# Two V buffers, a reordered load queue and interleaved low parts in a complex attention tower

**Profiler page.** One profiled execution on the slowest core, in us unless ns is written; L12 is line 12 of the kernel. 1 busy time (PEld: TensorE's weight loads), 2 busy tenths in 40 slices (PEclk: granted clock), 3 DMA queues, 4 the chain that ended last, 5 costly groups with the idle time before them and its releaser, 6 DMA issues.

```text
span 3256.6 us, 37011 instructions
## 1 busy us (share of the span) xinstructions
PE 2930.6 (90%) x12768; PEld 2375.9 (73%) x12768; DVE 1405.3 (43%) x1650; ACT 959.3 (29%) x1550; POOL 1365.1 (42%) x1280
## 2 busy tenths in 40 slices
PE   8989999989998989899998897898773698989998
PEld 6878887878887778688777686777662577766676
DVE  0130121121021665412276456678765486755615
ACT  3253213243312234310224230033220334334224
POOL 7545426545525037161206456026766244444200
PEclk9999999999999999999999998999886899999999
DMA  8768757767756775764876676567753855554221
GB/s 263 242 191 247 228 177 252 244 199 240 231 185 214 233 225 172 218 197 149 266 215 204 196 237 199 168 213 242 225 189 99 258 178 188 191 156 141 75 83 48
DMA packets 467302, 641.37 MB, mean 197 GB/s; under 512 B 42049, under 2 KB 199745, under 8 KB 466626
## 3 DMA queue, kind: packets, MB, share of 16 engines
q1 hardware_dynamic: 357824, 442.08, 44.1%
q10 hardware_dynamic: 108290, 197.11, 18.4%
q0 software_dynamic: 1024, 0.07, 0.1%
HBM read 462.39 MB, written 176.72 MB: 196 GB/s over the span
## 4 chain that ended last, share of the span: by engine, by line
PE 51%; POOL 19%; DMA 11%; issue 9%; DVE 5%; SPq 3%; ACT 2%; POOLq 0%; ACTq 0%; DVEq 0%
PE ps L1341 16%; PE ps L1342 16%; PE ps L1343 16%; POOL pv L752 7%; POOL pv L756 5%; DMA vv<-qkv_scratch 4%; POOL ao L758 3%; DMA raw<-enc_w 2%; DMA w_lo<-late_lo_scratch 2%; DMA qk<-qkv_scratch 1%; SPq L353 1%; POOL w_lo L711 1%; POOL strength L785 1%; POOL a_lo L711 1%; PE ps L1538 1%
## 5 line engine op out<-in xcount | busy, mean ns | idle before, releaser
L930 ACT ACTIVATE w_hi<-raw 128x512 fp32r<-128x512 f32 x780 | 485.0, 630 | 1523.0 <-PE ps L1343 1132.3
L1341 PE MATMUL ps<-a_hi,w_hi 128*128 128x512 f32 x1456 | 590.7, 406 | 113.5 <-ACT w_hi L930 61.8
L1341 PE MATMUL ps<-w_hi,a_hi 128*128 128x512 f32 x1568 | 618.3, 394 | 38.5 <-DMA w_lo<-enc_lo_scratch 13.5
L1342 PE MATMUL ps<-w_lo,a_hi 128*128 128x512 f32 x1568 | 614.7, 392 | 0.0
L1343 PE MATMUL ps<-w_hi,a_lo 128*128 128x512 f32 x1568 | 614.6, 392 | 0.0
L1342 PE MATMUL ps<-a_lo,w_hi 128*128 128x512 f32 x1456 | 578.4, 397 | 0.0
L1343 PE MATMUL ps<-a_hi,w_lo 128*128 128x512 f32 x1456 | 577.9, 397 | 0.0
L711 POOL TENSOR_TENSOR w_lo<-raw,w_hi 128x512 fp32r<-128x512 f32 x312 | 405.0, 1299 | 384.2 <-ACT w_hi L930 382.2
L1341 PEld LDWEIGHTS ps<-a_hi,w_hi 128*128 128x128 f32 x1456 | 281.1, 193 | 182.0 <-issue 96.7
L1341 PEld LDWEIGHTS ps<-w_hi,a_hi 128*128 128x128 f32 x1568 | 297.0, 189 | 112.2 <-issue 27.9
L752 POOL TENSOR_TENSOR pv<-sm,vv 128x512 f32<-128x512 f32 x128 | 147.0, 1148 | 476.6 <-DVE sm L1777 362.6
(11 more groups left out here) (169 smaller groups left out, 3330.1 us busy)
## 6 DMA issues: line engine op xcount, KB each, us to landing
raw<-enc_w SPq DMA_DIRECT2D x560, 256.0 KB, 3.5
enc_lo_scratch<-w_lo SPq DMA_DIRECT2D x280, 256.0 KB, 3.6
w_lo<-enc_lo_scratch ACTq DMA_DIRECT2D x280, 256.0 KB, 3.0
qkv_scratch<-stage ACTq DMA_DIRECT2D x192, 256.0 KB, 2.6
w_lo<-late_lo_scratch ACTq DMA_DIRECT2D x184, 256.0 KB, 3.4
qk<-qkv_scratch SPq DMA_DIRECT2D x160, 256.0 KB, 5.9
raw<-xs SPq DMA_DIRECT2D x96, 256.0 KB, 3.8
late_lo_scratch<-pre_lo SPq DMA_DIRECT2D x72, 256.0 KB, 3.4
```

Of the source, the lines that this page charges most:

```text
L930: act.activation(dst, raw[:, j, 0:width], ACT.Identity).then_inc(hi_done, 1)
L1341: pe.matmul(out, lh, rh, start=start, stop=False)
L1342: pe.matmul(out, lh, rl, start=False, stop=False)
```

**Old kernel.**

| what | value |
|---|---|
| median of 3 runs (lowest to highest) | 3255.14 us (3250.4 to 3258.64) |
| the profiled execution, its own time / its span | 3258.4 us / 3256.6 us |
| TensorE matmul busy (PE) | 2930.6 us, 90% |
| DVE busy | 1405.3 us, 43% |
| GpSimd busy (POOL) | 1365.1 us, 42% |
| ScalarE busy (ACT) | 959.3 us, 29% |
| mean granted TensorE clock | 0.954 |
| PE busy from 2300 to 2400 us | 73.25 of 100 us, granted clock 0.88 |
| PE busy from 2400 to 2500 us | 56.38 of 100 us, granted clock 0.79 |
| PE busy from 2500 to 2600 us | 56.91 of 100 us, granted clock 0.77 |
| the late weights `wts` written (L1784, 4 times) | 2179.7 us the first, 2444.7 us the last |
| SyncE's queue waiting at the output stores (L381), 1750 to 2600 us | 272.8 us in 16 waits |

**Task.**

```python
h = gelu(layernorm(x @ W1.T + b1)); s = (h @ W2.T + b2).reshape(B, N, D)   # sr, si; B=1024, N=4, D=512
qr, kr, vr = heads(sr @ Wq_r.T + bq_r), heads(sr @ Wk_r.T + bk_r), heads(sr @ Wv_r.T + bv_r)   # the same for i
ar = einsum(qr, kr) + einsum(qi, ki)
ai = einsum(qi, kr) - einsum(qr, ki)
w = softmax(sqrt(ar**2 + ai**2 + 1e-8) * HD**-0.5)
out_r, out_i = einsum(w, vr), einsum(w, vi)
attn_r, attn_i = out_r @ Wo_r.T + bo_r, out_i @ Wo_i.T + bo_i
R = einsum(attn_r, int_Wr) - einsum(attn_i, int_Wi)
I = einsum(attn_r, int_Wi) + einsum(attn_i, int_Wr)
...                                     # phases, sums over pairs, a measured amplitude z
y = relu(relu(concat(z, x) @ W_top1 + b1) @ W_top2 + b2) @ W_top3
```

**Change tried.**

1. In encoder steps 2 and 3, the places of output stores, V loads and Q and K loads in SyncE's queue move between the quads.
2. Late attention on GpSimd gets a second V buffer (`vv_b`) and a second output buffer (`ao_b`), used in turn; their loads and stores get new places in the queue.
3. The first late loads of Q and K: group 0 of tile 0 goes to `qk`, group 1 to the `vv` and `ao` buffers, group 3 to `qk2`. Sums and differences of Q and K overwrite part 0 in place of filling a third part.
4. The low parts of the first four dense quads are made between the rows of GpSimd's last late group.
5. In the last stream ScalarE does the softmax functions ahead of the last quad's high parts.

```diff
--- before.py
+++ after.py
@@ -75,7 +75,7 @@
 
 
 OWN = [(0, 3), (1, 3), (2, 3), (3, 3), (3, 2)]
-POOL_GROUPS = [3, 3, 3, 2]
+POOL_VALUES = 11
 R_AHEAD = {2: range(0, 6), 3: range(6, 8)}
 
 SET0_MIX, SET1_MIX = 12 * N, 16 * N + 4
@@ -151,6 +151,8 @@
         vv2 = [place(f"vv2_{i}", [P, 2, N, P], F32, s0 + (24 + 20 * i) * KB) for i in range(2)]
         ao2 = [place(f"ao2_{i}", [P, 2, N, P], F32, s0 + (28 + 20 * i) * KB) for i in range(2)]
         qk2 = place("qk2", [P, 2, 3, N, P], F32, s0 + 32 * KB)
+        vv_b = place("vv_b", [P, 2, N, P], F32, s0 + 52 * KB)
+        ao_b = place("ao_b", [P, 2, N, P], F32, s0 + 56 * KB)
         sup = place("sup", [P, BT, 2, D], F32, s0 + 24 * KB)
         rl = place("rl", [P, 2, 2, N, 256], F32, s0 + 40 * KB)
         uu = place("uu", [P, 2, N, 256], F32, s0 + 56 * KB)
@@ -254,6 +256,8 @@
         qk2_loaded = sem("qk2_loaded")
         r_loaded = [sem(f"r_loaded{c}") for c in range(3)]
         r_products, r_scored = sem("r_products"), sem("r_scored")
+        qk_b_loaded = sem("qk_b_loaded")
+        v_b_loaded, ao_b_stored = sem("v_b_loaded"), sem("ao_b_stored")
         products = sem("products")
         scored = sem("scored")
         weights_done = sem("weights_done")
@@ -355,10 +359,18 @@
 
             def mix_qk(tile, g):
 
-                if tile == 0 and g < 3:
-                    item_qk(2, 0, g, BT)
-                else:
-                    item_qk(2, tile, g, tile + BT, (qk, qk2)[g % 2], (qk_loaded, qk2_loaded)[g % 2], 2)
+                item_qk(2, tile, g, tile + BT, (qk, qk2)[g % 2], (qk_loaded, qk2_loaded)[g % 2], 2)
+
+            def first_qk():
+
+                sp.wait_ge(r_products, 2 * BT * G)
+                for w in range(2):
+                    for c in range(2):
+                        sp.dma_start(qk[:, w, c, :, :], heads_of(qkv[2 + c, w, :, 0], 0)).then_inc(qk_loaded, 16)
+                sp.wait_ge(ao_stored, BT * G * 32 + 32)
+                for w, buffer in enumerate((vv, ao)):
+                    for c in range(2):
+                        sp.dma_start(buffer[:, c, :, :], heads_of(qkv[2 + c, w, :, 0], 1)).then_inc(qk_b_loaded, 16)
 
             def r_qk(i):
 
@@ -489,30 +501,30 @@
                     item_qk(0, it, g, it)
                 quads_to(14)
                 out_v(i0, 0, i0, 1)
-                quads_to(15)
+                quads_to(17)
                 out_v(i0, 1, i0, 2)
-                quads_to(17)
+                quads_to(19)
+                item_qk(0, i1, 2, i1)
+                quads_to(20)
                 out_v(i0, 2, i0, 3)
-                quads_to(19)
-                out_v(i0, 3, i1, 0)
-                item_qk(0, i1, 2, i1)
                 quads_to(21)
                 item_qk(0, i1, 3, i1)
-                quads_to(24)
+                quads_to(23)
+                out_v(i0, 3, i1, 0)
+                quads_to(25)
                 r_loads(0, 3)
                 quads_to(27)
                 out_v(i1, 0, i1, 1)
                 quads_to(28)
-                r_loads(3, 5)
-                quads_to(29)
+                r_loads(3, 6)
+                quads_to(30)
+                r_loads(6, 9)
                 out_v(i1, 1, i1, 2)
-                r_loads(5, 8)
-                quads_to(30)
+                r_loads(9, 12)
+                quads_to(31)
                 out_v(i1, 2, i1, 3)
-                r_loads(8, 12)
-                quads_to(31)
+                r_loads(12, 16)
                 item_out(0, i1, 3, i1 * G + 3)
-                r_loads(12, 16)
 
 
             def mix_quads(half, n, qs, first=0, last=RING):
@@ -580,66 +592,74 @@
 
 
 
+            def late_v(tile, g):
+                buffer, loaded = ((vv, v_loaded), (vv_b, v_b_loaded))[(3 * tile + g) % 2]
+                for c in range(2):
+                    sp.dma_start(buffer[:, c, :, :], heads_of(qkv[2 + c, 2, :, tile], g)).then_inc(loaded, 16)
+
             def late_out(tile, g):
-                item_out(1, tile, g, BT * G + 3 * tile + g)
+                buffer, stored_ = ((ao, ao_stored), (ao_b, ao_b_stored))[(3 * tile + g) % 2]
+                sp.wait_ge(pv_step, (BT * G + 3 * tile + g) * 24 + 27)
+                for c in range(2):
+                    sp.dma_start(heads_of(att[1, c, :, tile], g), buffer[:, c, :, :]).then_inc(stored_, 16)
 
             def mix_stream(n):
                 last = n == N - 1
                 mix_quads(0, n, (1,))
                 if n:
                     store_ri(0, n - 1)
+                    late_out(n - 1, 0)
+                    late_v(n - 1, 2)
                 mix_quads(0, n, (2,))
                 if not last:
                     mix_qk(n + 1, 0)
+                mix_quads(0, n, (3,))
                 if n:
                     late_out(n - 1, 1)
-                    item_v(2, n - 1, 2)
-                mix_quads(0, n, (3,))
+                    late_v(n, 0)
                 if not last:
                     mix_qk(n + 1, 1)
-                if n:
-                    late_out(n - 1, 2)
-                    item_v(2, n, 0)
                 if n == 1:
                     own_v(0)
                     own_v(1)
                 if not last:
                     mix_quads(0, n + 1, (0,))
-                    mix_qk(n + 1, 2)
                 else:
                     dense_quads(0, 0, 1)
-                late_out(n, 0)
-                item_v(2, n, 1)
+                if n:
+                    late_out(n - 1, 2)
+                    late_v(n, 1)
                 if not last:
+                    mix_qk(n + 1, 2)
                     mix_qk(n + 1, 3)
 
             mix_quads(0, 0, (0,))
 
             LAST_UNITS = 16 * (STEPS - 1) * 3 * N
             sp.wait_ge(stored[0], LAST_UNITS + 16 * 2 * N + 16)
-            sp.wait_ge(r_products, 2 * BT * G)
-            for g in range(3):
-                mix_qk(0, g)
+            first_qk()
+            item_qk(2, 0, 2, BT, back=2)
             for b in range(BT):
                 sp.wait_ge(stored[b], 16 * STEPS * 3 * N + 16)
-            item_v(2, 0, 0)
             mix_qk(0, 3)
+            late_v(0, 0)
+            late_v(0, 1)
             for n in range(N):
                 mix_stream(n)
 
             own_out(0)
             own_v(2)
+            late_out(BT - 1, 0)
             dense_quads(0, 1, 2)
             store_ri(0, N - 1)
             own_out(1)
             own_v(3)
             dense_quads(0, 2, 4)
-            late_out(BT - 1, 1)
-            dense_quads(0, 4, 5)
             own_out(2)
             own_v(4)
-            dense_quads(0, 5, 6)
+            dense_quads(0, 4, 6)
             own_out(3)
+            late_out(BT - 1, 1)
             dense_quads(0, 6, 8)
             own_out(4)
 
@@ -737,29 +757,43 @@
                 for k in range(KX):
                     low(c0 + 2 * k, 2 * k % RING, a_hi[:, k, :], a_lo[:, k, :])
 
-            def value(it, g, r, k=None, weights=sm[:, 4]):
+            def value(it, g, r):
 
 
                 c, n = r // N, r % N
-                k = it * G + g if k is None else k
+                k = it * G + g
                 if r == 0:
                     pool.wait_ge(weights_done, it + 1)
                     pool.wait_ge(v_loaded, k * 32 + 32)
                     pool.wait_ge(ao_stored, k * 32 + 32)
+                value_row(k, r, sm[:, 4, N * g + n], vv, ao)
+
+            def late_value(tile, g, r):
+
+                j, n = 3 * tile + g, r % N
+                if r == 0:
+                    pool.wait_ge(weights_done, tile + BT + 1)
+                    if j % 2:
+                        pool.wait_ge(v_b_loaded, 32 * (j // 2) + 32)
+                        if j > 1:
+                            pool.wait_ge(ao_b_stored, 32 * (j // 2))
+                    else:
+                        pool.wait_ge(v_loaded, 32 * (BT * G + j // 2) + 32)
+                        pool.wait_ge(ao_stored, 32 * (BT * G + j // 2) + 32)
+                value_row(BT * G + j, r, wts[:, tile, N * g + n], (vv, vv_b)[j % 2], (ao, ao_b)[j % 2])
+
+            def value_row(k, r, weights, v, out):
+                c, n = r // N, r % N
                 done = Count(pv_step, k * 24 + 3 * r)
 
                 pool.wait_ge(pv_step, done.now + 3)
                 pool.tensor_tensor(pv[:, :].rearrange("p (a d) -> p a d", d=HD),
-                                   weights[:, N * g + n, :, None].broadcast_to([P, 8, HD]),
-                                   vv[:, c].rearrange("p m (h d) -> p (m h) d", d=HD), ALU.mult).then_inc(pv_step, 1)
+                                   weights[:, :, None].broadcast_to([P, 8, HD]),
+                                   v[:, c].rearrange("p m (h d) -> p (m h) d", d=HD), ALU.mult).then_inc(pv_step, 1)
                 pool.wait_ge(pv_step, done.next() + 3)
                 pool.tensor_tensor(pv2[:, :], pv[:, 0:2 * P], pv[:, 2 * P:4 * P], ALU.add).then_inc(pv_step, 1)
                 pool.wait_ge(pv_step, done.next() + 3)
```

(52 more changed lines are left out.)

**Estimate beforehand.** The prediction took TensorE, missing weights, to bound the last two encoder steps and GpSimd the first mixer half. Its terms, 37 + 10 + 10 + 13 - 15 = 55 us, gave 3200 us, range 3168 to 3242.

**After the run.** Run time went down by 3.7%.

The kernel after takes 3137.76 us, median of 4 runs (3127.18 to 3140.9), against 3256.11 us beside it (3250.4 to 3258.64). The ratio is 0.9633, 95% interval 0.9607 to 0.9659.

What follows compares the result with a forecast made beforehand.

Steps and rivals of the forecast that it cites:

- the encoder term: Last two encoder steps: a third of TensorE's 39.1 us of waits for weights goes, 13 us.
- the streams of the first mixer half: First mixer half: weight loads no longer held behind outputs save a third of TensorE's 32.8 us of weight waits, 10 us.
- the earlier dense product: End of first mixer half: low parts set between GpSimd's values let TensorE start its dense product some 37 us earlier.
- the store of the last output: Dense product: last late output's store no longer sits behind dense quads, freeing the last dense chunk's loads, about 10 us.
- contention: DMA and DVE, which has its own values to do in the dense stretch: a loss of 15 us.
- The 26.4 us for a group: First mixer half: GpSimd's time per group; two such groups must follow the last tile's weights, ready at 2444.7 us.
- the waits for V and the low parts: GpSimd's late groups: 74.3 us in ten V waits go, not all gained; low parts start at about 2475 us.
- The way in which it could have ended slower: SyncE's queue: waiting for all sixteen early outputs before first late loads delays every weight 15 us or more, about 3270 us.
- the queue as the cause: Encoder steps and streams: SyncE's queue holds weight loads behind GpSimd's outputs, causing part of TensorE's waits for weights.

**Why the direction was right and the size was half.**

**The main cause.** The change made the kernel 3.7% faster (ratio 0.9633), where 55 us or 1.7% had been forecast, because it removes two costs that lie one behind the other. In the last two encoder steps SyncE's queue, which loads the weights, stood at stores of attention outputs that GpSimd hadn't finished; with the new order of that queue alone, put into the kernel before, the time fell from 3249.49 to 3197.17 us, 52.6 us by the ratio. In the first mixer half GpSimd waited 74.3 us in ten waits for its next V. The second buffers took that away: a kernel with both of them and the queue's order of before in the streams takes the same 0.9632 of before, and with single V and output buffers it is 42.6 us slower. The low parts between the last values bring the dense product forward: made after all the values, they cost 18.5 us. All of the change but the encoder order is worth 59.1 us.

**Where it failed: the encoder term.** The prediction took a third of the 39.1 us in which TensorE waited for high parts of weights, 13 us. The order alone brought four times that. The whole forecast missed by 64 us (55 and 119.5 us), and 40 us of it are this term. Three things were wrong in the step, and the runs show each.

1. The third. At three places, near 1310, 1840 and 1970 us, TensorE stalled because the queue stood for a store. These stalls didn't shrink with the later stores but went: from 1300 to 1350 us TensorE ran 155 matmuls before and 217 after, from 1950 to 2000 us 145 and 223. Two of the stalls, 12.5 and 12.3 us, make 24.7 of the 39.1 us; with the order alone 15.5 us of the 39.1 us are left.
2. The name of the wait. At the third place and just behind it TensorE's waits are put down to DVE (12.7 us for `s_lo`, the low parts of an input, and 7.5 us for `stage`, the additions that empty its results), and the prediction, which has TensorE stand "for little but missing weights", counted only those put down to weights. With the stores of each step's first tile alone moved these two stayed (13.6 and 7.8 us), with the whole order they went, so they belong to the same queue. The way is seen in the trace: behind the store stood loads of Q and K, DVE stood 15.20 us for them, and its low parts `s_lo` come after those scores in its order. With the whole change DVE's waits for Q and K from 1900 to 2010 us fell from 38.2 to 12.4 us, with the order alone to 12.9 us.
3. The clock. In four stretches of 50 us the idle time was 44.9 us, but 239 matmuls were missing against full stretches, 54 us at 225 ns. The granted clock there was 0.86 to 0.91, and behind the stall of 12.5 us one matmul started every 0.43 us until 4.9 us after its end, and every 0.23 us after that. A stall costs its idle time and the slow matmuls after it, and the prediction had no term for these. The Trainium skill, page "TensorE: Matmul & The Clock Gate", section "What's actually happening", has the array fall to 1.2 GHz after idling and return to 2.4 GHz when busy; these rows agree: of the eight stretches shown of the two kernels, the four that hold a long stall have a clock below 1.00.

**Also too small: the streams of the first mixer half.** For everything behind the encoder steps the terms were 37 us for the earlier dense product, 10 us for the store of the last output, 10 us for the streams, less 15 us for contention: 42 us, measured 59.1 us. The term that was mis-sized is the streams' one. Their stretch, between the first and the last late weights, fell from 265.0 to 231.2 us, 33.8 us where 10 had been forecast. The prediction left the last weights where they were but for this, and took a third of TensorE's 32.8 us of waits for weights. But the weights were themselves late for the same reason: taking the second buffers out of that kernel, and nothing else, makes the streams take 256.6 us in place of 232.8, and TensorE waits 34.9 us for weights in place of 7.1. The way is read from the queue's order and these waits: with V late, outputs are late, the queue stands longer at their stores (196.6 us in place of 135.7), and weights of the streams and DVE's Q and K come late behind them. 8.4 us of the 33.8 are there without the second buffers, and their cause stays open.

**Right in size, in part by luck: the dense product.** With the last late weights taken as given, the first low part was to come 37 us earlier. From these weights to it the kernel before takes 67.4 us and the kernel after 33.8 us, 33.6 us less. The three terms of the dense product, 37 + 10 - 15 = 32 us, met the 29.3 us by which that stretch shrank (31.5 us without the encoder order), but two of them have nothing behind them. The store of the last late output was no wait: in the kernel before the queue issues it at 2536.53 us, right behind the load of 2536.09 us. The diff also puts it behind six dense quads in place of four, so that it sits further back, not ahead of them. And the 15 us of contention appear in no run. The 26.4 us for a group was misread too: from 2213.56 to 2239.92 us it runs to the next load of V and holds the store's issue, while the group ends at 2238.36 us. Eleven groups with ten waits took from 2180.1 to 2512.1 us, 332.0 us less 74.3 us, so 23.4 us each.

**Right: the waits for V and the low parts.** The waits for V ended, and the low parts between the last values were worth 18.5 us; TensorE's wait for them is 18.0 us longer when they come last. The way in which it could have ended slower, that waiting for all early outputs ahead of the first late loads would delay every weight, did not happen: from the last encoder addition to the first late weights it takes 68.1 us, before 65.2 us.

**Right in part: the queue as the cause.** It holds for the encoder steps. For the streams it needs care: with both buffers but the late stores and the Q and K loads at their old places the queue stood 135.7 us at those stores, and the time was 0.9632 of before, the same as with 3.5 us of such waits. With single buffers it stood 196.6 us, and TensorE waited 34.9 us for weights. That a wait costs only where it outlasts what the ring of weights holds ahead fits these runs, but none varied it.

**What to carry to other kernels.**

Where one in-order queue feeds the engine that bounds the kernel and also waits for a slower engine, give each such wait a place where it is already over. Look for the stalls by counting matmuls per stretch against a full stretch, not by the name of what ended the wait: that count (125 missing matmuls, 28 us) forecast well what moving the stores of the first tile alone would bring (28 us), while 20.2 us of waits that the same queue caused bore the name of DVE. A load that can start only when its buffer's last reader is done made GpSimd wait 7.4 us each time here (74.3 us in ten waits), and through the queue it cost the other engines as well; but a long wait in a queue is no cost by itself.

**What the runs showed of the hardware.**

GpSimd's multiplication of 128x512 takes 1.04 us at some times and 1.8 to 2.0 us at others. Timeline of the kernel after, GpSimd:

```profile
2374.97 2.03 POOL L790 TENSOR_TENSOR pv<-wts,vv_b 128x512 f32<-128x512 f32 x1
2377.08 0.74 POOL L794 TENSOR_TENSOR pv<-pv 128x256 f32<-128x256 f32 x1
...
2378.43 1.91 POOL L790 TENSOR_TENSOR pv<-wts,vv_b 128x512 f32<-128x512 f32 x1
```

and DVE in the same microseconds:

```profile
2374.88 1.22 DVE L1933 TENSOR_TENSOR prod<-wts,vv 128x1024 f32<-128x1024 f32 x1
2376.13 2.04 DVE L1935 TENSOR_REDUCE ao<-prod 128x256 f32<-128x1024 f32 x1
2378.20 1.23 DVE L1933 TENSOR_TENSOR prod<-wts,vv 128x1024 f32<-128x1024 f32 x1
```

Both long multiplications start inside one of DVE's with two inputs and end 0.9 us after it does (the second: DVE until 2379.43, GpSimd until 2380.34), while the addition of 0.74 us that runs inside DVE's reduction is not longer than the one at 2361.13 us, when DVE is idle (0.74 us). The Trainium skill, page "SBUF — State Buffer", section "SBUF: two separate sides", says that DVE and GpSimd share a port pair that one instruction holds whole, and that a DVE operation with two SBUF inputs contends for it with a GpSimd operation that reads SBUF; this trace agrees. An estimate from these rows: a group of eight rows would take 19.8 us at the pace of the undisturbed rows (2.48 us from one to the next, at 2357.53 and 2360.01 us) and 27 us at that of the disturbed ones (3.34 us, at 2378.43 and 2381.77 us), so the length of a group depends on what DVE does beside it.
